# Narrow mask products, a selector that turns the outputs, and two small operations moved to GpSimd

**Trace summary.** The page is one execution under the profiler, slowest core; times in us unless marked ns, Lnnn a source line. Parts: engine busy times, 40 slices in busy tenths (PEclk is TensorE's granted clock), DMA queues, the critical chain, the costliest instruction groups (busy, mean ns, idle before and its releaser), DMA issues.

```text
span 611.8 us, 13465 instructions
## 1 busy us (share of the span) xinstructions
PE 537.3 (88%) x4010; PEld 354.4 (58%) x4011; DVE 388.2 (63%) x1017; ACT 333.7 (55%) x722; POOL 169.9 (28%) x231
## 2 busy tenths in 40 slices
PE   2999667997999987577999999999985997999987
PEld 1422144554666654366888777887864554666654
DVE  4699945752333327894999999999965651333334
ACT  6311057331333336784999999999977331333331
POOL 0377710071232230373021212122110063132330
PEclk9999967998999999895999999999998997999999
DMA  8970000013111008475744314412000013111104
GB/s 295 352 133 0 1 1 1 1 52 50 35 41 31 27 6 169 149 221 176 261 121 132 85 54 118 122 56 79 3 2 1 1 44 53 34 34 37 29 8 139
DMA packets 79500, 48.25 MB, mean 79 GB/s; under 512 B 11284, under 2 KB 75722, under 8 KB 79460
## 3 DMA queue, kind: packets, MB, share of 16 engines
q1 hardware_dynamic: 76968, 43.58, 25.5%
q0 software_dynamic: 2496, 4.22, 2.1%
HBM read 32.11 MB, written 16.58 MB: 80 GB/s over the span
## 4 chain that ended last, share of the span: by engine, by line
PE 63%; DVE 17%; issue 9%; ACT 8%; DMA 1%; POOL 1%; DVEq 0%; ACTq 0%; SPq 0%; POOLq 0%
PE PS L793 8%; PE PS L630 8%; PE PS L610 7%; PE PS L615 7%; PE PS L810 5%; PE PS L538 4%; PE PS L622 3%; ACT xn L1325 3%; DVE PS L939 3%; PE PS L545 3%; PE PS L750 3%; DVE arena L948 2%; PE PS L769 2%; PE PS L550 2%; PE PS L755 2%
## 5 line engine op out<-in xcount | busy, mean ns | idle before, releaser
L1447 ACT ACTIVATE xT<-PS,nmax 128x256 f32<-128x256 f32 x256 | 101.3, 489 | 12.6 <-DVE nmax L1229 11.6
L1522 POOL DMA_INDIRECT token_out<-arena,slot_ids x46 | 45.2, 982 | 129.2 <-DVE arena L1104 129.2
L1225 DVE TENSOR_REDUCE mxs<-PS 128x4 f32<-128x1024 f32 x64 | 78.4, 1224 | 2.2
L1454 ACT COPY arena<-PS 128x512 f32<-128x512 f32 x128 | 70.7, 626 | 0.6 <-PE PS L793 0.6
L793 PE MATMUL PS<-C,xT 128*128 128x128 f32 x512 | 69.9, 280 | 1.1 <-ACT arena L1454 0.9
L1385 ACT COPY arena<-PS 128x512 f32<-128x512 f32 x46 | 27.0, 586 | 79.6 <-PE PS L622 79.6
L630 PEld LDWEIGHTS PS<-w3t,arena 128*128 128x128 f32 x368 | 44.5, 191 | 34.6 <-issue 34.6
L1104 DVE COPY arena<-PS 128x128 f32 (+1 forms) x46 | 13.4, 292 | 79.8 <-PE PS L630 79.8
L793 PEld LDWEIGHTS PS<-C,xT 128*128 128x128 f32 x512 | 56.0, 143 | 6.1 <-ACT xT L1447 1.0
L630 PE MATMUL PS<-w3t,arena 128*128 x368 | 52.6, 286 | 3.2 <-ACT arena L1385 3.2
L1516 POOL DMA_INDIRECT slot_rows<-xn,slotu x32 | 31.1, 971 | 82.6 <-DVE slotu L1059 73.5
(11 more groups left out here) (153 smaller groups left out, 1002.1 us busy)
## 6 DMA issues: line engine op xcount, KB each, us to landing
arena<-query_parts SPq DMA_DIRECT2D x96, 128.0 KB
query_parts<-arena SPq DMA_DIRECT2D x12, 384.0 KB, 3.6
w<-w_dram SPq DMA_DIRECT2D x2, 2048.0 KB, 14.2
arena<-key_parts SPq DMA_DIRECT2D x24, 128.0 KB
slot_rows<-crow SPq DMA_DIRECT2D x2, 1483.5 KB, 11.9
arena<-slot_rows SPq DMA_DIRECT2D x46, 64.5 KB, 1.8
w3t<-w_dram SPq DMA_DIRECT2D x8, 256.0 KB, 5.9
arena<-token_out SPq DMA_DIRECT2D x8, 256.0 KB, 3.6
```

Source lines behind the costliest of these rows:

```text
L1225: nc.vector.tensor_reduce(mxs[:, k % 2], main, AX_X, ALU.max).then_inc(s_max.sem, 1)
L1447: nc.scalar.activation(pr[:, k % 2, a], main[:, a], ACT.Exp, scale=SCALE, bias=nmax[:, (k // HG) % 2, h:h + 1]).then_inc(s_exp.sem, 1)
L1454: nc.scalar.copy(prT[:, k % 2, 2 * a:2 * a + 2].rearrange("p a t -> p (a t)"), PS[:, 5 + a])\
L1522: pool.indirect_dma_start(token_out[:, :], bass.IndirectOffsetOnAxis(ap=slot_ids[:, s:s + 1], axis=0), er[:, s], None, bounds_check=TOK - ...
```

**Timings so far.**

| what | value |
|---|---|
| time, median of 3 runs | 616.01 us (614.9 to 616.83) |
| profiled execution's own time, and its span | 613.98 us, 611.8 us |
| busy share of the span: PE, DVE, ACT, POOL | 88%, 63%, 55%, 28% |
| L1222 merge by mask, x64 | mean 690 ns |
| L1225 row maximum, x64 | mean 1224 ns |
| L1229 bound, x64 | mean 162 ns |
| L1270 copy of the weighed values, x64 | mean 288 ns |
| L1261 argument, x16, and L1241 denominator, x16 | mean 408 ns, mean 172 ns |
| L1553 padding of a value tile on GpSimd, x16 | mean 291 ns |

**Reference program.**

```python
y = layernorm(x)                               # 8 batches, 256 tokens, 128 channels
Q, K, V = split_heads(y @ Wq), split_heads(y @ Wk), split_heads(y @ Wv)   # 16 heads of 8
r = sinusoid_rel_pos(256, 8)
term1 = einsum('bhqd,bhkd->bhqk', Q, K)
term2 = einsum('bhqd,kd->bhqk', Q, r)
term3 = einsum('hd,bhkd->bhk', u, K)[:, :, None, :]
term4 = einsum('hd,kd->hk', v, r)[None, :, None, :]
scores = (term1 + term3 + rel_shift(term2 + term4)) / sqrt(8)
attn = softmax(scores, axis=-1)
x = x + einsum('bhqk,bhkd->bqhd', attn, V).reshape(8, 256, 128) @ Wo + bo
```

**Change tried.** One product per group of 32 query rows now writes the mask for several heads, over at most 33 key columns, and it is issued at the end of the step before, ahead of the scores that add to it. The weighed outputs are turned by a product with 36 columns of the identity into free columns of bank 7, ahead of the weighing product of that step. VectorE copies those 144 columns one unit later than before, and takes the reciprocal in the unit after (`LAG` 6 in place of 5). The argument of the extra term and the sum of the denominator move from VectorE to GpSimd: the first stands at the head of each tile's turn there, the second in `finish_tile`.

```diff
--- before.py
+++ after.py
@@ -46,6 +46,7 @@
 HG = 4
 UPB = QT * (H // HG)
 UNITS = BATCH * UPB
+OC = (HG * (DH + 1))
 BODY = 2 * UPB
 VW = 32
@@ -729,7 +730,7 @@
                 pe.wait_ge(b_tokv.sem, b_tokv.item(2 * NC - 1))
                 pe.wait_ge(b_nsd.sem, b_nsd.item(0))
-                def scores(i, k, tile_out):
+                def scores(i, k):
                     u = i * BODY + k
                     k = k % BODY
                     par, qt, hg = k // UPB, (k // HG) % QT, k % HG
@@ -747,9 +748,7 @@
                                 pe.wait_ge(s_exp.sem, s_exp.spare(u * HG + (a + 1), 2 * HG))
                             if qt == 0:
-                                nc.tensor.matmul(main[:, a], qup[par][0:STK + 1, h, q], kst[par][0:STK + 1, h],
-                                                 start=(a % 2 == 0), stop=False, skip_group_check=True)
-                                ins = nc.tensor.matmul(main[:, a, 0:P], cb[:, 0], cb[:, 1],
+                                ins = nc.tensor.matmul(main[:, a], qup[par][0:STK + 1, h, q], kst[par][0:STK + 1, h],
                                                        start=False, stop=True, skip_group_check=True)
                             else:
                                 ins = nc.tensor.matmul(main[:, a], qlo[par][0:STK, h, q], kst[par][0:STK, h],
@@ -759,9 +758,6 @@
                     def other_side():
                         pe.wait_ge(s_pick.sem, s_pick.spare(u, 1))
-                        if tile_out is not None:
-
-                            pe.wait_ge(s_otc.sem, s_otc.item(tile_out))
                         for a in range(HG):
                             h = HG * hg + a
                             other = PS[:, 4, a * P:(a + 1) * P]
@@ -769,19 +765,34 @@
                                 ins = nc.tensor.matmul(other, qlo[par][0:STK, h, q], kst[par][0:STK, h, q],
                                                        start=(a == 0), stop=True, skip_group_check=True)
                             else:
-                                nc.tensor.matmul(other, qup[par][0:STK + 1, h, q], kst[par][0:STK + 1, h, q],
-                                                 start=(a == 0), stop=False, skip_group_check=True)
-                                ins = nc.tensor.matmul(other, cb[:, 0], cb[:, 1], start=False, stop=True,
-                                                       skip_group_check=True)
+                                ins = nc.tensor.matmul(other, qup[par][0:STK + 1, h, q], kst[par][0:STK + 1, h, q],
+                                                       start=False, stop=True, skip_group_check=True)
                         return ins
-                    if tile_out is None:
-                        other_side()
-                        ins = all_keys()
+                    other_side()
+                    ins = all_keys()
+                    ins.then_inc(s_scores.sem, 1)
+
+                def hide_next(i, k):
+
+                    u = i * BODY + k
+                    k = k % BODY
+                    qt = (k // HG) % QT
+                    if qt == 0:
+                        pe.wait_ge(s_exp.sem, s_exp.spare(u * HG + HG - 1, 2 * HG))
+                        places = [PS[:, 2 * (k % 2) + b].rearrange("p (a j) -> p a j", a=2) for b in range(2)]
                     else:
-                        all_keys()
-                        ins = other_side()
-                    ins.then_inc(s_scores.sem, 1)
+                        pe.wait_ge(s_pick.sem, s_pick.spare(u, 1))
+                        places = [PS[:, 4].rearrange("p (a j) -> p a j", a=HG)]
+                    for place in places:
+                        heads = place.shape[1]
+                        for g in range(P // VW):
+                            rows = slice(VW * g, VW * (g + 1))
+                            cols = slice(VW * g, min(VW * (g + 1) + 1, P))
+                            wide = cols.stop - cols.start
+                            nc.tensor.matmul(place[rows, :, cols], cb[:, 0, rows],
+                                             cb[:, 1, cols].rearrange("p (a j) -> p a j", a=1).to_broadcast([P, heads, wide]),
+                                             start=True, stop=False, tile_position=(0, VW * g), skip_group_check=True)
                 def turn(u, k):
                     k = k % BODY
@@ -795,15 +806,30 @@
                         if a % 2 == 1:
                             ins.then_inc(s_turn.sem, 1)
-                def weigh(i, k):
+                def turn_out(first, tile):
+
+                    for a in range(HG):
+                        ins = nc.tensor.matmul(PS[:, 7, P + a * OC:P + (a + 1) * OC], osb[:, (first + a) % (2 * HG)],
+                                               ident.rearrange("p (h w) -> p h w", w=VW)[:, :, 0:DH + 1],
+                                               start=True, stop=True)
+                    ins.then_inc(s_ot.sem, 1)
+
+                def weigh(i, k, rows_out, rows_back, more):
                     u = i * BODY + k
                     k = k % BODY
                     par, hg = k // UPB, k % HG
-                    pe.wait_ge(s_col.sem, s_col.item(u * 2 + 1))
-                    if k % UPB == 0:
+                    if more:
+                        pe.wait_ge(s_col.sem, s_col.item(u * 2 + 1))
+                    if k % UPB == 0 and more:
                         pe.wait_ge(b_vring.sem, b_vring.item(i * 2 + par))
-                    pe.wait_ge(s_avc.sem, s_avc.spare(u, 1))
+                    pe.wait_ge(s_avc.sem, s_avc.spare(u, 1) if more else s_avc.item(UNITS - 1))
+                    if rows_back is not None:
+                        pe.wait_ge(s_otc.sem, s_otc.item(rows_back))
+                    if rows_out is not None:
+                        turn_out(k - 5, rows_out)
+                    if not more:
+                        return
                     for j in range(QT):
                         for a in range(HG):
                             h = HG * hg + a
@@ -814,35 +840,24 @@
                                                    skip_group_check=True)
                     ins.then_inc(s_av.sem, 1)
-                def turn_out(i, k, u_min):
-
-
-                    pe.wait_ge(s_avc.sem, s_avc.item(i * BODY + (k - 5)))
-
-                    pe.wait_ge(s_otc.sem, s_otc.spare(i * (BODY // HG) + (k - 8) // HG, 1))
-                    pe.wait_ge(s_pick.sem, s_pick.item(i * BODY + (k - 1) if u_min is None else min(u_min, UNITS) - 1))
-                    for a in range(HG):
-                        ins = nc.tensor.transpose(PS[:, 4, a * P:(a + 1) * P], osb[:, (k - 8 + a) % (2 * HG)], ident)
-                    ins.then_inc(s_ot.sem, 1)
-
                 def step(i, k, u_min=None):
                     u = i * BODY + k
                     free_run = u_min is None
-                    turns = k % HG == 0 and (free_run or u_min >= 8)
-                    if turns:
-                        turn_out(i, k, u_min)
+                    rows_out = i * (BODY // HG) + (k - 8) // HG
                     if free_run or u_min < UNITS:
-                        tile_out = i * (BODY // HG) + (k - 8) // HG if turns else None
-                        if k >= BODY:
-                            scores(i + 1, k - BODY, tile_out)
-                        else:
-                            scores(i, k, tile_out)
+                        scores(*((i + 1, k - BODY) if k >= BODY else (i, k)))
                     if free_run or 2 <= u_min < UNITS + 2:
                         turn(u - 2, k - 2)
-                    if free_run or 3 <= u_min < UNITS + 3:
-                        weigh(i, k - 3) if k - 3 < BODY else weigh(i + 1, k - 3 - BODY)
-
+                    if free_run or u_min >= 3:
+                        weigh(*((i, k - 3) if k - 3 < BODY else (i + 1, k - 3 - BODY)),
+                              rows_out if k % HG == 0 and (free_run or u_min >= 8) else None,
+                              rows_out if k % HG == 1 and (free_run or u_min >= 9) else None,
+                              free_run or u_min < UNITS + 3)
+                    if free_run or u_min + 1 < UNITS:
+                        hide_next(*((i, k + 1) if k + 1 < BODY else (i + 1, k + 1 - BODY)))
+
+                hide_next(0, 0)
                 for k in range(5):
                     step(0, k, k)
                 with pe.Fori(0, UNITS // BODY - 1) as i:
@@ -1205,7 +1220,7 @@
                 nc.vector.scalar_tensor_tensor(out=nsd[:], in0=PS[:, 6, 0:NT * H].rearrange("p (n h) -> p n h", h=H),
                                                scalar=-SCALE, in1=last_q, op0=ALU.mult, op1=ALU.add).then_inc(b_nsd.sem, 1)
-                def pick_and_max(i, k, rows):
+                def pick_and_max(i, k):
                     u = i * BODY + k
                     kk = k % BODY
                     qt, hg = (kk // HG) % QT, kk % HG
@@ -1223,8 +1238,6 @@
```

(50 more changed lines are left out.)

**After the run.** The edit cost 8.8% of the run time.

The changed kernel takes 669.62 us (669.19 to 671.04) against 615.54 us before: 1.0878 times as long, with a 95% interval from 1.086 to 1.0895. That is slower, as forecast, but by 54 us and not by 25: the time lies above the range.

The account below looks back on a forecast made before the run. The prediction took ScalarE's wait for GpSimd's argument to bound the loop: a tile takes 12.1 us, 1.7 more than now. From 616 us, 25 us for 15 waits and 3 us for padding were said to give 641 us, range 626 to 652.

Parts of the forecast that it names:

- GpSimd works in order: In the loop, GpSimd makes tile j+1's argument only after finishing tile j, near 395.5 us; ScalarE, wanting it after unit 4j+8's exponentials, waits.
- The wait is about 2.3 us a tile: ScalarE stands still ahead of its next copies for about 2.3 us a tile; 15 such waits make 25 us.
- padding adds 3 us in all: After every second tile GpSimd pads two value tiles (291 ns each) ahead of the argument, six times, 3 us more.
- ScalarE's own pace: In the loop, 2.39 us between units' exponentials; the lighter TensorE and VectorE alone would let a tile approach about 9.8 us.
- Nothing else changes in what the instructions take: Assumed for the loop without being stated: instructions keep their times beside the forecast changes; no size given.
- The rival: ScalarE's wait fits into slack as reciprocal and GpSimd come earlier; tile about 9.8 us, kernel near 606 us; faster: chance 0.10.

**Why the direction was right and the size wrong.**

The main cause is ScalarE's wait for the argument of the extra softmax term. GpSimd now makes the argument of tile j+1 only after it has finished tile j, and that waits for the reciprocal of tile j, which VectorE now takes one unit (one of a tile's four groups of heads) later. ScalarE sat idle 42.0 us over 15 tiles ahead of its small exponential. With the argument still on GpSimd but ahead of the wait for the copied outputs the kernel took 612.68 us, against 669.62 us for the change as it stands: 57 us hang on a place in a list.

The loss splits into three parts by the runs. From 612.68 us (no wait) to 652.25 us (the wait, with TensorE kept busy through it) it is 39.6 us, the wait itself. From there to 669.62 us it is 17.4 us, what the lower clock costs, or a little more if the added products cost something themselves. And 612.68 us is 2.1 us under the 614.76 us of the kernel before in the same runs, which is all that the lighter TensorE and VectorE bring. The kernel before took 615.54, 614.76 and 614.68 us in the three sets of runs, so these parts are good to about 1 us.

Point by point:

- *GpSimd works in order, so the argument comes after the finished tile, and ScalarE and its copies wait.* This held. The Trainium skill, in "PSUM — Partial Sum Buffer", section "Engine vs sequencer instructions", says that the queues of ScalarE, VectorE and GpSimd are strictly first in, first out. The trace agrees: the argument at 410.17 follows the finishing product at 409.13 and the padding at 409.48, though the bounds it needs were there some 7 us earlier, at 402.94.
- *The wait is about 2.3 us a tile, and padding adds 3 us in all.* That makes 37.5 us; measured were 42.0 us. The order of events was right, and the size a little low: the waits with padding ahead were six, as forecast, but the others took 2.5 to 2.7 us.
- *Apart from the wait a tile falls to ScalarE's own pace, 4 x 2.39 us and 0.2 for the small exponential, 9.8 us.* This step failed. Without the wait, with the argument early on GpSimd, a tile takes 10.38 us, against 10.49 before. TensorE was lightened only a little: it is busy 19.45 us of the stretch from 400 to 420 us in that run, against 20.00 before, as turning the outputs didn't go away (the selector needs 0.98 us, where the four transposes took 0.66). The step of TensorE that turns outputs still takes 3.1 us there (388.42 to 391.54), VectorE waits 0.4 us for its scores, and TensorE waits 0.3 to 0.5 us for exponentials of ScalarE ahead of the mask products. That these waits are what holds the tile at 10.38 us is read from the trace; no run tests it. The sum took 0.6 us a tile off for a gain that isn't there, some 9 us in all. 2.39 us was about the shortest distance between two units in a loop that took 10.49 / 4 = 2.62 us a unit in the mean; it was no pace that the whole loop could keep.
- *Nothing else changes in what the instructions take.* The sum assumed this without saying it, and it is the other step that failed, and the larger miss. TensorE stands idle for 2.3 us in each wait (32.7 us in 14 times), and the mean granted clock falls from 1.00 to between 0.77 and 0.91 in the 20 us stretches from 320 to 480 us. Behind the wait that ends at 411.20 us the clock is 0.50 (1.2 GHz) until 414 us, and turning and weighing take 1.97 and 1.08 us in place of 1.04 and 0.64. The Trainium skill, in "TensorE: Matmul & The Clock Gate", section "What's actually happening", describes a gate between 2.4 and 1.2 GHz that activity opens. The trace agrees, with 0.50 after the wait and 1.00 again from 415 us on. The other waits were followed by 1.14 to 1.97 us of turning, as the clock fell sooner or later behind them. With five float32 products that nobody reads in TensorE's idle time the clock stayed at 1.00, a tile took 13.02 in place of 14.0 us, and 17.4 us came back.
- *The rival, that the wait fits into slack and the kernel ends near 606 us.* There was no slack. Even with the wait removed the kernel ends at 612.68 us.

So the tile was forecast at 12.3 us with the padding, and took 14.0: 1.0 us of the difference is the clock, 0.6 the pace that was credited, and 0.3 the longer wait. These add up to 1.9 and not 1.7 us, as a part of each wait costs nothing: with TensorE kept busy the mean wait of 2.79 us added 2.64 us to a tile (13.02 against 10.38). The forecast also added up wrongly: 616, 25 and 3 us make 644 and not 641, which is small against what was missed.

**What to carry to other kernels.**

When an operation moves to a queue that is mostly empty, ask what stands ahead of it in that queue and what that waits for, not how busy the queue is: GpSimd was 28% busy, and one place in its list was worth 57 us. Two moves that cost nothing by themselves (the argument to GpSimd in the kernel before, 614.82 us, and the rest of the change with its later reciprocal, 614.38 us) can together make a chain of waits that costs 54 us. When a change puts a wait into a loop, price the wait on top of the pace that the whole loop shows, and look whether TensorE stands idle in it: here its work after the wait ran at the lower clock.

**What the hardware showed that was not expected.**

- Work that nobody reads, in TensorE's idle time, made the kernel faster: 669.62 to 652.25 us, with the clock at 1.00 in place of 0.77 to 0.91 in the mean of 20 us stretches. Without it, idle stretches of 2.1 to 2.8 us, one in a tile, were each followed by a clock of 0.50 (1.2 GHz) for a part of TensorE's next work.
- Four float32 products of 36 columns with 128x128 weights take 0.98 us in eight instructions, longer than four float32 transposes of 128 columns in four (0.66 us). Fewer columns bought nothing here.
- With 18 short products more in each tile, TensorE stood still for some 3.5 us at two turns of its loop, with no wait shown, in the one execution that was profiled, the longest of four (663.81 us, the others 651.25 to 658.73). With five longer products in their place the profile, of an execution of 653.70 us, has no such gap. The cause was not tested, and whether the shorter executions had the gap is not shown.
